# Halved first loads, paired bias products, expert banks taken over in parts, and a new common order

## Chip, cores and metric

One core of a Trainium2 chip runs the kernel; seven cores are idle. The metric is device time in microseconds (us) of one execution, as the median of several runs. TensorE multiplies matrices, VectorE and ScalarE do elementwise work and empty the PSUM banks, GpSimd (POOL in the profile) takes powers and some elementwise work, and SyncE (SP) issues every DMA.

## The reference

Eight sequences of 375 tokens with 128 channels pass through five layers; all arithmetic is fp32. In short:

```
h = 10 * conv15(x) / sqrt(window sum of x*x) + bias           # 361 tokens, 64 channels
h = h + attention(layernorm(h))                               # softmax over axis 1
h = h + selected_ffn(layernorm(h))                            # half of the tokens, gelu, weighted
h = h + linear_state(layernorm(h))                            # scan over tokens, decay 0.97
h = h + mixture(layernorm(h))                                 # 8 experts, 64 -> 256 -> 64, top 2 of 8
```

In the mixture each expert e normalises its input, scales it by ln_g[e] and shifts it by ln_b[e], multiplies by W1[e], adds b1[e], applies gelu, multiplies by W2[e] and adds b2[e]. The shift by ln_b is folded into the first bias: the kernel works out W1[e].T @ ln_b[e] + b1[e] once, and calls the result b1f.

## The kernel before

The eight sequences are four pairs, 0 to 3. The two sequences of a pair lie in the two 64-row halves of the partitions, or in two PSUM banks, and the 361 tokens (padded to 363) in three tiles of 121. For each pair n there are three groups of steps. An.* is the front: the squares of x (sq), the convolution in two halves for each sequence (conv0a, conv0b, conv1a, conv1b; 8 passes each), the window sums (win), their division (combine), normalisation, attention (t1, proj, sc0 to sc2, exp, values, pv, v), and the selected ffn (t2, router, up0, up1, ffn_down, rank, fback, norm2). Bn.* is the linear state layer (t3, dx, usum, denoms, carry, gram, linear, t4, dy, embed, eback) and the gates of the mixture (norm5, x5, split, t5, logits, ex, gate, gT, gA, gB, gC). Xn.u is the first product and gelu of half an expert (16 units of a pair), Yn.e the second product of an expert, Zn.e its gate and sum, XFn the end of a pair. S.* is set-up work: S.band rounds a constant, S.bias works out b1f, S.w0 to S.w7 scale W1 on GpSimd.

The list ORDER is the common order. Every engine walks it from start to end and emits its own part of each step, so each engine executes in that order, strictly, and semaphores join them. A step is "late" on an engine whenever what stands ahead of it in the list waits. For example ScalarE meets A1.sq ahead of A0.conv1b, and VectorE meets S.bias ahead of A0.values.

SP issues the loads in the order written in its block: the convolution weights, xT of pair 0, x_nat of pair 0, the rest of pack 0, xT of pair 1, pack 1, x_nat of pair 1, packs 2 and 3, then x of the pairs 2 and 3 when their buffers come free, and the four stores. xT holds x with channels in partitions, x_nat has 125 partitions of three tokens each. Pack 3 holds W1, W2 and the biases.

The front uses two banks of PSUM (A_BANKS), the linear layer three (B_BANKS), the first expert product two to six (UP_BANKS), the second one or two (DOWN_BANKS). A pair's expert units wait at unit 0 for every bank that the pair uses. Names of the profile: gate_room and hid_room are buffers that share their space with xT, x_nat, cs and others of pair 1, so a row may say gate_room for x_nat of pair 1; pack stands for constants, and also for prod and acc, which lie in the space of W1.

Of the kernel before, what the change touches and what calls it, by code (L numbers as in the profile page):

```python
# [65 lines left out]
TURN = (1, 1, 2, 3)  # L66
A_BANKS = ((0, 1), (2, 3), (0, 1), (0, 1))
B_BANKS = ((4, 5, 6), (2, 3, 7), (2, 3, 7), (2, 3, 7))
UP_BANKS = ((4, 5), (4, 5, 0, 1), (4, 5, 0, 1), (4, 5, 0, 1, 2, 3))
# [8 lines left out]
    B0.denoms A2.combine B1.dx1 B0.carry0 A2.norm0 B0.carry1 S.w2 S.w3 B1.usum A2.t1 A2.proj S.w4 B0.gram0 A2.sc0  # L78
    A2.sc1 B1.denoms S.w5 A2.sc2 B0.gram1 S.w6 S.w7 A2.exp B1.carry0 B1.carry1 A2.values B0.linear B1.gram0 A2.pv
    A2.v B1.gram1 B0.norm4 A3.sq A2.norm1 B1.linear A2.t2 B0.t4 A2.router B0.dy0 B1.norm4 B0.dy1 A2.up0 B0.embed  # L80
    A2.up1 A2.rank B0.eback B1.t4 B1.dy0 B1.dy1 B0.norm5 B0.twice6 A2.ffn_down B1.embed B1.eback B0.x5 B0.split
    A2.fback B0.t5 B0.logits A3.conv0a B0.ex B1.norm5 B1.twice6 B0.gate B1.x5 A3.conv0b A3.conv1a B1.split B0.gT
    B0.gA B1.t5 B0.gB B1.logits B1.ex A3.conv1b B1.gate B0.gC X0.0 A3.win A2.norm2 A3.combine A3.norm0 B1.gT X0.1
    Z0.0 B1.gA X0.2 B1.gB Y0.0 B1.gC X0.3 B2.t3 Z0.1 X0.4 A3.t1 B2.dx0 B2.dx1 Y0.1 B2.usum X0.5 A3.proj X0.6 Y0.2
    A3.sc0 B2.denoms A3.sc1 B2.carry0 X0.7 A3.sc2 A3.exp X0.8 B2.carry1 Z0.2 B2.gram0 B2.gram1 A3.values B2.linear
    B2.norm4 X0.9 A3.pv Y0.3 Z0.3 B2.t4 X0.10 B2.dy0 B2.dy1 A3.v B2.embed B2.eback A3.norm1 X0.11 Z0.4 B2.norm5 Y0.4
# [1364 lines left out]
```

## Time and profile before

| what | value |
|---|---|
| median of 3 runs | 370.08 us (368.03 to 370.27) |
| the profiled execution, whole | 369.2 us |
| its span, first to last instruction | 367.0 us |
| TensorE busy, share of the span | 313.8 us, 86% |
| VectorE, ScalarE, GpSimd busy | 210.7, 158.2, 107.9 us |
| mean granted TensorE clock | 0.881 |
| bytes moved by DMA | 9.67 MB |

A granted clock of 1.00 is 2.4 GHz, of 0.50 is 1.2 GHz. The times in rows count from the first instruction of the span. TensorE's matmuls overlap, so that a group's length is more than the sum of its distances; fp32 products count as two passes each.

### The profile page before, as it was taken

To read this page: it belongs to the slowest core of one execution; us is meant where nothing else is said; L and a number is where in the kernel's file an instruction comes from. 1 tells how busy PE (TensorE), PEld (TensorE's weight loads), DVE (VectorE), ACT (ScalarE), POOL (GpSimd) and SP (SyncE) were. 2 spreads that over 40 slices of the span, in tenths; PEclk is the share of its full clock that TensorE was granted. 3 is DMA by queue.
4 is the path that set the end of the run, shared out by engine and by line. 5 is a ranking of instruction groups with operands and counts; after the bars stand their busy time and mean duration, and the time that the engine had idled before them with its cause. 6 is when DMAs were issued, how large, how long until landed. Compare 5 with 4: busy or idle time off the path is not lost. (4 is left out here: it accounts for less than half of the span.)

```text
span 367.0 us, 4833 instructions
## 1 busy us (share of the span) xinstructions
PE 313.8 (86%) x1532; PEld 195.6 (53%) x1532; DVE 210.7 (57%) x811; ACT 158.2 (43%) x369; POOL 107.9 (29%) x128
## 2 busy tenths in 40 slices
...
DMA packets 2368, 9.67 MB, mean 26 GB/s; under 512 B 208, under 2 KB 692, under 8 KB 2088
## 3 DMA queue, kind: packets, MB, share of 16 engines
...
q14 instruction: 12, 0.10, 0.1%
...
## 5 line engine op out<-in xcount | busy, mean ns | idle before, releaser
L839 ACT ACTIVATE hid_room<-PS,b1f 128x363 f32<-128x363 f32 x128 | 62.6, 565 | 33.3 <-PE PS L659 28.0
L1255 POOL TENSOR_TENSOR roots<-roots,mhalf 121x6 f32<-121x6 f32 x24 | 34.9, 1453 | 98.9 <-DVE roots L893 69.6
L659 PE MATMUL PS<-x5T,w1s 128*128 128x364 f32 x256 | 55.7, 354 | 0.9 <-ACT gate_room L825 0.9
L659 PEld LDWEIGHTS PS<-x5T,w1s 128*128 128x128 f32 x256 | 42.4, 195 | 15.3 <-ACT hid_room L839 8.3
L674 PE MATMUL PS<-hid_room,pack 128*64 128x363 f32 x256 | 46.3, 486 | 0.6 <-DVE pack L1205 0.6
L1341 POOL TENSOR_TENSOR pack<-pack 128x363 f32<-128x363 f32 x28 | 24.0, 856 | 60.7 <-DVE pack L1205 60.5
L1205 DVE SCALAR_TENSOR_TENSOR pack<-PS,pack,gate_room 128x363 f32<-128x363 f32 x32 | 18.9, 592 | 38.9 <-PE PS L674 38.9
L396 PE MATMUL PS<-xT,pack 128*128 128x364 f32 x96 | 35.4, 530 | 5.5 <-DMA xT<-in_x_T 5.5
L396 PEld LDWEIGHTS PS<-xT,pack 128*128 128x128 f32 x96 | 20.3, 216 | 18.4 <-issue 10.0
L674 PEld LDWEIGHTS PS<-hid_room,pack 128*64 128x64 f32 x256 | 16.4, 138 | 20.2 <-issue 15.8
L1260 POOL TENSOR_TENSOR columns_a<-columns_a,mhalf 121x6 f32<-121x6 f32 x4 | 5.6, 1398 | 47.8 <-DVE columns_a L922 47.8
L754 ACT ACTIVATE probs<-probs,columns_a 121x361 f32<-121x361 f32 (+1 forms) x18 | 9.9, 551 | 16.8 <-DVE columns_a L968 16.8
L562 PE MATMUL PS<-u 128*121 128x363 f32 (+2 forms) x72 | 16.7, 388 | 0.0
L562 PEld LDWEIGHTS PS<-u 128*121 128x121 f32 x72 | 12.2, 192 | 6.0 <-issue 1.8
L377 PE MATMUL PS<-vT,pack 64*128 64x363 f32 x48 | 13.6, 516 | 0.8 <-DVE u L1107 0.7
L455 PE MATMUL PS<-gq,xnT 64*121 64x361 f32 (+1 forms) x36 | 10.5, 581 | 4.3 <-DVE columns_a L961 4.3
L878 DVE BATCH_NORM_STATS2 stats<-res 121x6 f32<-121x64 f32 x96 | 13.7, 212 | 0.6
L825 ACT ACTIVATE gate_room<-PS 128x363 f32<-128x363 f32 x32 | 12.9, 483 | 1.8 <-PE PS L639 1.8
L883 DVE BATCH_NORM_AGGREGATE moments<-stats 121x2 f32<-121x6 f32 x144 | 12.3, 154 | 2.5
L396 PE MATMUL PS<-gate_room,pack 128*128 128x364 f32 x32 | 12.3, 543 | 0.0
L961 DVE CUSTOM_DVE_ANT_0 probs<-PS,pack 121x361 f32<-121x361 f32 (+1 forms) x18 | 8.3, 489 | 5.1 <-PE PS L455 2.9
L930 DVE CAST sqs<-sq 125x6 fp32r<-125x6 f32 x4 | 0.7, 166 | 18.0 <-ACT xnat L730 10.6
...
## 6 DMA issues: line engine op xcount, KB each, us to landing
...
```

What stands on the lines that cost most here:

```text
L377: return mm(dst[:, 0:TT], w[rows_of(h), 128 * c:128 * (c + 1)], src[rows_of(h), :], start=True, stop=True)
L396: last = mm(bank[:, 0:TT + 1], conv_w[:, 2 * D * k:2 * D * (k + 1)], xT[:, h, 2 * k:2 * k + TT + 1], start=(k == 0), stop=(k == TAPS - 1))
L562: last = mm(gram_bank(pair)[n][0:TP, at_col:at_col + w], z[:, h, c, tok(i)], z[:, h, c, TP * i:TT], start=(c == 0), stop=(c == HC - 1))
L659: last = mm(PS[banks[k % len(banks)]][:, 0:TW], w1s[:, part, e, 128 * c:128 * (c + 1)], x5T[pair % 2][:, h, :], start=(part == 0), stop=(p ...
L674: last = mm(PS[banks[e % len(banks)]][rows_of(h), 0:TT], w2[:, HC * e + c, :], hid[:, e % 2, h, c, :], start=(c == 0), stop=(c == HC - 1))
L825: act(gateB[pair % 2][:, e, :], b_bank(pair)[(2 + e) % 3][:, 0:TT], ACT.Copy).then_inc(ac["gB"], 1)
L839: act(hid[:, e % 2, h, c, :], PS[banks[k % len(banks)]][:, 0:TT], ACT.Gelu, bias=b1f[:, HC * e + c:HC * e + c + 1]).then_inc(ac["hid"], 1)
L878: last = V.bn_stats(st[:, q, :], source(q))
L883: last = V.bn_aggr(mv[n][k][:, q, :], st[:, q, :])
L1205: V.scalar_tensor_tensor(prod[:, e % 2, :], PS[banks[e % len(banks)]][:, 0:TT], eb2[:, e:e + 1], gateB[pair % 2][:, e, :], ALU.add, ALU.mu ...
L1255: P.tensor_tensor(s["rstd"][:, :], s["ve"][:, :], mhalf[0:TP, :], ALU.pow).then_inc(ln_rs[n], 1)
L1341: P.tensor_tensor(acc[:, (e + 1) % 2, :], acc[:, e % 2, :], prod[:, e % 2, :], ALU.add).then_inc(po["acc"], 1)
```

## The change

- Loads. The convolution weights and xT of pair 0 come in halves, interleaved, each with a semaphore of its own; xT of every pair comes one sequence at a time. x_nat and the stores are cut into the partitions 0 to 111 and the rest (13 or 9). x_nat of pair 1 goes ahead of pack 1. Two small loads put ln_b (bTb) into both row halves.
- Bias products. S.bias becomes S.b0 to S.b3, of two experts each; the two products of an expert take the two row halves of W1 (which holds a copy in each) and the banks 6 and 5. VectorE adds b1 once for each of the two banks, in S.b3.
- Expert banks. UP_BANKS lists a bank for each of the 128 products. A product waits for the last user of its own bank alone; the first 8 products of pair 1 use the banks 4 and 5 and the first 8 of pair 3 the banks 4, 5, 0 and 1, and the rest the wider sets.
- ORDER is new as a whole. Among what moves: A1.sq behind A0.norm0 (from ahead of A0.conv1b), A1.win behind A0's scores, A2.sq ahead of A0.sc1, A1.win and A0.values ahead of S.b3, A1.fback ahead of B0.dx0, X1.0 ahead of B2.gA, X3.0 to X3.3 ahead of B3's gates.
- Some pairs of semaphores become one that counts to two, and a set-up step k with dummy products is written that no entry of ORDER names.

```
-UP_BANKS = ((4, 5), (4, 5, 0, 1), (4, 5, 0, 1), (4, 5, 0, 1, 2, 3))
+EARLY = 8
+UP_BANKS = tuple([(4, 5)[k % 2] for k in range(32)] + [(4, 5)[k % 2] for k in range(EARLY)]
+                 + [(4, 5, 0, 1)[k % 4] for k in range(32 - EARLY)] + [(4, 5, 0, 1)[k % 4] for k in range(32)]
+                 + [(4, 5, 0, 1)[k % 4] for k in range(EARLY)] + [(4, 5, 0, 1, 2, 3)[k % 6] for k in range(32 - EARLY)])
...
-    A0.sq S.band A0.conv0a A0.conv0b A0.conv1a A1.sq A0.conv1b A0.win A0.combine A0.norm0 A1.conv0a A1.conv0b
-    A1.conv1a A0.t1 A1.conv1b A0.proj A1.win A0.sc0 A0.sc1 A0.sc2 A1.combine S.bias A0.exp A1.norm0 A1.t1 A0.values
-    A0.pv A1.proj A0.v S.w0 A1.sc0 A1.sc1 A0.norm1 A1.sc2 A0.t2 A1.exp A0.router A0.up0 A1.values A1.pv A0.up1
-    A0.ffn_down A0.rank A0.fback A1.v A1.norm1 A2.sq A2.conv0a A2.conv0b A2.conv1a A0.norm2 A1.t2 A1.router A1.up0
-    B0.t3 A1.up1 A1.rank B0.dx0 A1.ffn_down A1.fback A1.norm2 B0.dx1 A2.conv1b B0.usum B1.t3 S.w1 B1.dx0 A2.win
...
-    B2.ex A3.up1 A3.rank Y0.7 B2.gate Z0.7 A3.ffn_down A3.fback A3.norm2 B2.gT B2.gA B2.gB B2.gC X1.0 XF0 B3.t3 X1.1
...
+    A0.sq A0.conv0a S.band A0.conv0b A0.conv1a A0.conv1b A0.win A0.combine A0.norm0 A1.sq A1.conv0a A1.conv0b
+    A1.conv1a A0.t1 S.b0 A1.conv1b A0.proj A0.sc0 A2.sq A0.sc1 A0.sc2 S.b1 A1.win A0.exp A0.values S.b2 S.b3
+    A1.combine A1.norm0 A0.pv A0.v S.w0 A1.t1 A0.norm1 A1.proj A1.sc0 A0.t2 A1.sc1 A1.sc2 A1.exp A0.router A0.up0
+    A0.up1 A1.values A1.pv A0.ffn_down A0.rank A0.fback A1.v A2.conv0a A2.conv0b A2.conv1a A0.norm2 A1.norm1 A1.t2
+    B0.t3 A1.router A1.up0 A1.up1 A1.rank A1.ffn_down A1.fback B0.dx0 A1.norm2 B0.dx1 B0.usum S.w1 B1.t3 S.w2
+    A2.conv1b B1.dx0 B1.dx1 A2.win B0.denoms B0.carry0 A2.combine S.w3 B0.carry1 B0.gram0 S.w4 A2.norm0 B1.usum
...
+    A2.ffn_down A2.fback B0.split A3.conv0a B1.norm5 B1.twice6 B0.t5 B0.logits B0.ex B1.x5 B1.split A3.conv0b
...
+    B2.logits B2.ex Y0.6 Z0.6 B2.gate A3.up0 Z0.7 Y0.7 A3.up1 B2.gT A3.rank A3.ffn_down XF0 A3.fback A3.norm2 X1.0
+    B2.gA X1.1 B2.gB X1.2 Z1.0 B2.gC Y1.0 B3.t3 X1.3 B3.dx0 B3.dx1 X1.4 B3.usum Y1.1 Z1.1 X1.5 X1.6 X1.7 X1.8
...
+    B3.t5 Y2.3 B3.logits Z2.4 Z2.5 X2.10 X2.11 B3.ex B3.gate Y2.4 Z2.6 X2.12 X2.13 Z2.7 Y2.5 X2.14 X2.15 Y2.6 X3.0
+    X3.1 B3.gT Y2.7 B3.gA X3.2 X3.3 XF2 B3.gB Y3.0 Z3.0 Z3.1 B3.gC X3.4 Z3.2 X3.5 X3.6 Y3.1 Y3.2 X3.7 Z3.3 Z3.4 X3.8
...
-                sp.dma_start(AL[AHEAD[pair]]["xT"], x_T[:, pair * G:(pair + 1) * G, :]).then_inc(xT_in[AHEAD[pair]], 16)
+                for h in range(G):
+                    sp.dma_start(AL[AHEAD[pair]]["xT"][:, h, :], x_T[:, pair * G + h, :]).then_inc(xT_in[AHEAD[pair]][h], 16)
...
-                sp.dma_start(AL[AHEAD[pair]]["xnat"], x_nat[:, pair * G:(pair + 1) * G, :, :]).then_inc(x_in[AHEAD[pair]], 16)
+                for lo, hi in ((0, 112), (112, XP)):
+                    sp.dma_start(AL[AHEAD[pair]]["xnat"][lo:hi], x_nat[lo:hi, pair * G:(pair + 1) * G, :, :]).then_inc(x_in[AHEAD[pair]], 16)
...
-                sp.dma_start(out[:, pair * Q:(pair + 1) * Q, :], outb[0:TP, :, :]).then_inc(out_st, 16)
+                for lo, hi in ((0, 112), (112, TP)):
+                    sp.dma_start(out[lo:hi, pair * Q:(pair + 1) * Q, :], outb[lo:hi, :, :]).then_inc(out_st, 16)
...
-            sp.dma_start(pack_sb[0][:, 0:cw], packs[0][:, 0:cw]).then_inc(conv_in, 16)
-            load_xT(0)
+            for k in range(2):
+                sp.dma_start(pack_sb[0][:, cw // 2 * k:cw // 2 * (k + 1)], packs[0][:, cw // 2 * k:cw // 2 * (k + 1)]).then_inc(conv_in[k], 16)
+                sp.dma_start(AL[0]["xT"][:, k, :], x_T[:, k, :]).then_inc(xT_in[0][k], 16)
...
             load_xT(1)
+            load_xnat(1)
             sp.dma_start(pack_sb[1][:, :], packs[1]).then_inc(pack_in[1], 16)
-            load_xnat(1)
+            b_col = at["bT"][1]
+            for h in range(G):
+                sp.dma_start(bTb[rows_of(h), :], packs[3][0:D, b_col:b_col + EXP]).then_inc(pack_in[3], 16)
...
                 if n == 0:
-                    te.wait_ge(w1s_set, EXP)
                     te.wait_ge(ac["x5T"], G * pair + G)
-                    te.wait_ge(ac["gB"], EXP * min(NP, pair + 1))
-                    if pair == 1:
+                    if pair == 0:
+                        te.wait_ge(w1s_set, EXP)
+                        te.wait_ge(ac["gB"], EXP)
+                for c in range(HC):
+                    g = HC * (UNITS * pair + n) + c
+                    bank = UP_BANKS[g]
+                    before = [k for k in range(g) if UP_BANKS[k] == bank]
+                    if before:
+                        te.wait_ge(ac["hid"], before[-1] + 1)
+                    elif bank in A_BANKS[NP - 1]:
                         te.wait_ge(ve_s["fy"], NP)
...
+                    elif bank in B_BANKS[NP - 1]:
+                        te.wait_ge(ac["gB"], EXP * NP)
...
-                if part == "bias":
-                    te.wait_ge(pack_in[3], 16)
-                    for n in range(EXP * HC):
-                        e, c = n // HC, n % HC
-                        last = mm(PS[6][:, n:n + 1], w1[0:D, e, 128 * c:128 * (c + 1)], bT[:, e:e + 1], start=True,
-                                  stop=True)
+                if part[0] == "b" and part != "band":
+                    k = int(part[1:])
+                    if k == 0:
+                        te.wait_ge(pack_in[3], 48)
+                    for e in (2 * k, 2 * k + 1):
+                        for c in range(HC):
+                            last = mm(PS[6 - c][:, e:e + 1], w1[rows_of(c), e, 128 * c:128 * (c + 1)], bTb[rows_of(c), e:e + 1],
+                                      start=True, stop=True)
                     last.then_inc(b1f_mm, 1)
...
-                    dv.wait_ge(b1f_mm, 1)
-                    V.tensor_tensor(b1f[:, :], PS[6][:, 0:EXP * HC], b1, ALU.add).then_inc(b1f_set, 1)
+                    dv.wait_ge(b1f_mm, 4)
+                    for c in range(HC):
+                        V.tensor_tensor(b1f[:, c::HC], PS[6 - c][:, 0:EXP], b1[:, c::HC], ALU.add).then_inc(b1f_set, 1)
```

## Rows read from the trace of the kernel before

**Rows 1.** The span in four stretches: busy us (and instructions) by engine, granted clock.
```profile
0.00:100.00 100.00, 80.19 (x306) 48.60 (x308) 42.49 (x205) 28.83 (x90) 16.46 (x20) 0.78 0.23 79
100.00:200.00 100.00, 80.52 (x392) 51.09 (x389) 76.60 (x298) 30.15 (x73) 39.31 (x48) 0.85 0.03 8
200.00:300.00 100.00, 92.97 (x500) 58.43 (x500) 66.07 (x234) 57.52 (x120) 30.82 (x35) 0.95 0.01 3
300.00:367.00 67.00, 60.15 (x342) 37.45 (x338) 25.58 (x74) 41.74 (x87) 21.34 (x27) 0.98 0.03 9
```

**Rows 2.** Timeline of TensorE, 5 to 45 us: start, length, what, idle time before.
```profile
5.48 12.21 PE L396 MATMUL PS<-xT,pack 128*128 128x364 f32 x32 [5.48 <-DMA xT<-in_x_T]
...
21.90 1.96 PE L412 MATMUL PS<-sqs,bandr 125*121 125x4 f32 x9 [4.21 <-DVE sqs L932]
23.72 2.68 PE L426 MATMUL PS<-pack,cs 128*121 128x64 f32 x12
26.20 9.64 PE L396 MATMUL PS<-gate_room,pack 128*128 128x364 f32 x24
...
38.94 0.83 PE L445 MATMUL PS<-xnT,wqk 64*64 64x363 f32 x4
...
40.74 0.87 PE L455 MATMUL PS<-gq,xnT 64*121 64x361 f32 x4
...
43.77 1.87 PE L455 MATMUL PS<-gq,xnT 64*121 64x361 f32 x4 [0.31 <-DVE columns_a L961]
```

**Rows 3.** Timeline of ScalarE and VectorE, 18 to 32 us.
```profile
18.86 0.31 ACT L730 ACTIVATE gate_room<-gate_room 125x128 f32<-125x128 f32 x1 [5.56 <-DMA gate_room<-in_x_nat]
...
20.62 0.45 ACT L736 ACTIVATE cs<-PS 64x363 f32<-64x363 f32 x1
...
31.23 0.56 DVE L903 TENSOR_TENSOR xn<-xc,roots 121x384 f32<-121x384 f32 x1 [1.30 <-POOL roots L1255]
```

**Rows 4.** Stretches of the first loads; last three columns granted clock, DMA share, GB/s.
```profile
2.00:22.50 20.50, 12.81 (x35) 7.71 (x36) 1.75 (x6) 5.54 (x27) 0.00 (x0) 0.94 0.98 328
22.50:30.50 8.00, 8.00 (x27) 6.20 (x28) 3.57 (x22) 0.00 (x0) 2.56 (x3) 0.51 0.32 132
```

**Rows 5.** Timeline of TensorE, 45 to 110 us.
```profile
48.20 6.98 PE L709 MATMUL PS<-pack 64*128 64x1 f32 x32
...
56.87 3.50 PE L465 MATMUL PS<-probs,vv 121*64 121x363 f32 x12
...
82.52 0.56 PE L373 MATMUL PS<-pack,gq 128*121 128x128 f32 x3 [0.76 <-ACT gq L772]
83.01 0.85 PE L474 MATMUL PS<-pack,gate_room 64*121 64x64 f32 x12
83.79 7.61 PE L396 MATMUL PS<-xT,pack 128*128 128x364 f32 x24
...
105.35 1.45 PE L531 MATMUL PS<-u,pack 128*64 128x363 f32 x8
```

**Rows 6.** Timeline of ScalarE and VectorE, 46 to 57 us.
```profile
46.99 0.60 ACT L754 ACTIVATE probs<-probs,columns_a 121x361 f32<-121x361 f32 x1 [6.71 <-DVE columns_a L968]
...
55.29 0.17 DVE L1243 TENSOR_TENSOR b1f<-PS,pack 128x16 f32<-128x16 f32 x1 [3.21 <-PE PS L709]
...
56.09 0.56 DVE L975 TENSOR_TENSOR vv<-xn,columns_a 121x384 f32<-121x384 f32 x1
```

**Rows 7.** Timeline of TensorE, 197 to 200 us, at full clock.
```profile
197.37 1.02 PE L412 MATMUL PS<-sqs,bandr 125*121 125x4 f32 x9
198.25 1.46 PE L426 MATMUL PS<-pack,cs 128*121 128x64 f32 x12
```

**Rows 8.** One stretch: busy us by engine (columns as in Rows 1).
```profile
247.00:268.00 21.00, 15.25 (x68) 7.78 (x65) 16.94 (x70) 12.98 (x24) 7.48 (x8) 0.87 0.00 0
```

**Rows 9.** Timeline of TensorE, 267 us.
```profile
267.43 1.58 PE L659 MATMUL PS<-x5T,w1s 128*128 128x364 f32 x4
```

**Rows 10.** Timeline of SP, the first DMA issue.
```profile
0.72 0.41 SPq L339 DMA_DIRECT2D pack<-in_pack  x1
```

More of the change, by code:

```diff
@@ L77 @@
-    B0.t3 A1.up1 A1.rank B0.dx0 A1.ffn_down A1.fback A1.norm2 B0.dx1 A2.conv1b B0.usum B1.t3 S.w1 B1.dx0 A2.win
[L78 to L86, printed above, removed]
@@ new lines @@
+    A2.t1 A2.proj B0.gram1 A2.sc0 S.w5 B1.denoms A2.sc1 A2.sc2 S.w6 S.w7 A2.exp B1.carry0 B0.linear A2.values A3.sq
+    B0.norm4 B1.carry1 B1.gram0 A2.pv A2.v B0.t4 B1.gram1 B0.dy0 A2.norm1 B1.linear A2.t2 B0.dy1 A2.router A2.up0
+    B1.norm4 B0.embed A2.up1 A2.rank B0.eback B1.t4 B1.dy0 B1.dy1 B0.norm5 B1.embed B1.eback B0.twice6 B0.x5
+    A2.ffn_down A2.fback B0.split A3.conv0a B1.norm5 B1.twice6 B0.t5 B0.logits B0.ex B1.x5 B1.split A3.conv0b
+    A3.conv1a B1.t5 B0.gate B1.logits B0.gT B1.ex B0.gA B0.gB B0.gC B1.gate X0.0 B1.gT A3.conv1b B1.gA X0.1 A3.win
@@ new lines @@
+    B1.gB A2.norm2 A3.combine B1.gC A3.norm0 Z0.0 X0.2 B2.t3 X0.3 B2.dx0 B2.dx1 Y0.0 A3.t1 B2.usum X0.4 X0.5 A3.proj
+    Y0.1 A3.sc0 Z0.1 B2.denoms A3.sc1 X0.6 B2.carry0 A3.sc2 Z0.2 A3.exp Y0.2 X0.7 B2.carry1 B2.gram0 B2.gram1
+    A3.values B2.linear Y0.3 A3.pv X0.8 Z0.3 B2.norm4 B2.t4 X0.9 B2.dy0 B2.dy1 A3.v B2.embed X0.10 B2.eback X0.11
+    Y0.4 Z0.4 B2.norm5 X0.12 A3.norm1 Y0.5 X0.13 X0.14 A3.t2 B2.twice6 Z0.5 B2.x5 B2.split X0.15 A3.router B2.t5
+    B2.logits B2.ex Y0.6 Z0.6 B2.gate A3.up0 Z0.7 Y0.7 A3.up1 B2.gT A3.rank A3.ffn_down XF0 A3.fback A3.norm2 X1.0
@@ L387, in conv @@
                 bank, xT = a_bank(pair)[h], AL[AHEAD[pair]]["xT"]
+                if pair == 0 and h == 0:
+                    te.wait_ge(conv_in[half], 16)
                 if half == 0:
-                    if pair == 0:
-                        te.wait_ge(conv_in, 16)
                     if pair >= 2:
```

78 lines of the change are left out of this document (37 added, 41 removed).

## Prediction

> **What bounds the kernel now.** I read the span in hundreds of microseconds first [rows 1]. TensorE is busy 313.8 of 367.0 us, so it is the engine that everything else feeds, but not evenly: the first 200 us hold 39.3 us without a matmul, at a mean granted clock of 0.78 and 0.85; the last 167 us hold 13.9 us, at 0.95 and 0.98 [rows 1]. The back is near what TensorE can do, and time is to be had in front. VectorE reaches 76.6 of 100 us only in the second hundred.
>
> Next I read TensorE's own timeline [rows 2]. The 32 convolution passes of pair 0 start at 5.48, when the whole conv pack and both rows of xT are in, and end at 17.69. Then nothing until 21.90: A0.win needs the copy of conv1's bank, and ScalarE's copy stood behind A1.sq, whose data came at 18.86, so it ran at 20.62 [rows 3]. Behind this gap the granted clock is 0.5, that is 1.2 instead of 2.4 GHz [rows 4]: A0.win takes 1.96, A0.combine 2.68, and 24 passes of A1's convolution 9.64 [rows 2], where the same work at the full clock takes 1.02, 1.46 and 7.61 [rows 5, 7].
>
> The next knot is S.bias: 32 passes in 6.98 us [rows 5]. VectorE's add behind it stood ahead of A0.values in VectorE's queue, waited 3.21 us for TensorE and began at 55.29; vv followed at 56.09 [rows 6]. The exponentials began at 46.99 [rows 6]; six of 0.5 to 0.6 end near 50.4. So A0.pv began at 56.87 [rows 5], some 5 us after its data could have been there.
>
> **The change part by part.** The profiled execution took 369.2 us, 2.2 above its span and 0.9 below the median of 370.08; I sum against 369.2.
>
> *First loads halved.* TensorE now needs half the conv pack and one row of xT, 445 KB instead of 890. At 328 GB/s [rows 4] the other half is 1.4 us of transfer. SP needs about 0.41 us for an issue [rows 10], and the two pieces wanted are its first two. Bounds are 0 and 1.4; I take 1.05, a start at 4.4, since the first issue and its latency remain. Seven more issues stand ahead of the last pack, some 3 us in all; the data engines are full to 22.5 us [rows 4], so they don't wait for an issue.
>
> *x_nat in 112+13.* From 2.0 to 22.5 the data engines are 0.98 busy; from 22.5 to 30.5 only 0.32, at 132 instead of 328 GB/s [rows 4]. 0.32 of 16 is five engines, and 8 us at 132 GB/s are 1.06 MB, near the 1.15 MB of three x_nat loads of 125 rows: I read this as the part of x_nat that five engines drag behind. Spread evenly, the last pack and all ahead of it, 7.0 MB, land by 2.0 + 21.4 = 23.4 us. What depends on it is S.b0, which waits for this pack on TensorE with A1.conv1b and A0.proj queued behind. TensorE reaches S.b0 at 27.9 (below), so an even spread costs nothing, and the latest landing, 30.5, costs 2.6 us. I take 0, as 23.4 is well clear. (The Trainium skill, "DMA: Bandwidth & Descriptors", Rules for kernel authors, speaks against such a split: two transfers to disjoint partition ranges serialise, so one shouldn't bother. By that the pack would land as late as now, which is the last rival below; the row of 0.32 speaks for the split.)
>
> *A1.sq behind A0's copies.* Convolution of pair 0: 4.4 + 12.2 = 16.6. The copy takes 0.5 to 0.6, so A0.win starts at 17.2 instead of 21.90. With the gap gone I take the full clock: A0.win 1.02, combine 1.46, A1's 24 passes 7.6, end at 27.2 against 35.84. The normalised x of pair 0 follows A0.win's end by 7.9 us (23.86 to 31.79, [rows 2, 3]), at 26.1, so A0.t1 isn't late. A0.t1 0.8 (to 27.9 or so), S.b0 0.6, A1.conv1b 2.5, A0.proj 0.8: 31.9 against 39.77. A1.win no longer stands ahead of A0.sc0: 32.4 against 40.74 [rows 2], **8.3 us** gained. If the clock falls all the same, 3.9 of it is lost.
>
> *A2.sq ahead of A0.exp.* ScalarE needs about 2 us for it (six of 0.3, as in [rows 3]), VectorE 0.4 behind it, between the scores. The scores last 6.2 us from A0.sc0 to the first exponential [rows 2, 6], with ScalarE idle, so it costs 0 while x_nat of pair 2 is in by 32.4; with 30.5 as the latest [rows 4], it is.
>
> *Bias products in pairs.* They are still 32 passes, but neighbours use other row halves and other banks, in four groups. The 64-row A1.v takes 0.85 for 12 passes in alternate halves, 0.071 each [rows 5]; the 128-row combine 0.122 [rows 7]. I scale the 0.218 of S.bias by that ratio to 0.127: 4.1 us instead of 6.98, eight of its passes in the earlier stretch. Bounds are no gain and half. (The Trainium skill, "TensorEngine Tiling (Array Packing)", Key Properties, says that changing the tiling mode drains TensorE, and four groups make two more changes than one; at one pass of 0.22 us each the sum would be 0.4 worse. A1.v of 64 rows ends at 83.86 and the 128-row convolution starts at 83.79 [rows 5], so I charge nothing.)
>
> A0's scores last 4.9 us on TensorE [rows 2] and now end at 37.3. Then S.b1 1.0, A1.win 2.0, S.b2 and S.b3 2.0, A1.combine 2.7, all at half clock: A0.pv at 45.1. Its vv, now ahead of S.b3 on VectorE, is ready at 43.0 (32.4 + 6.2 + 3.4 of exponentials + 0.9). Against 56.87 this is 11.8 us. From A0.pv to A0.fback it is 25.7 us now [rows 5]; in the new order A1.pv (as long as A0.pv, 3.50) stands between up1 and ffn_down. A part of it lies beside ScalarE's evaluation of up1; I charge 1.9, bounds 0 and 3.5, so A0.fback is at 72.6 instead of 82.52, 9.9 gained. Up to B0.usum, A2.conv1b (2.7) drops out, as it now comes behind, while B0.dx0 and ScalarE's copies of it, now behind A1.fback, come into line with about 3: 9.6, B0.usum near 96 instead of 105.35 [rows 5]. **I carry 9.0**; bounds 8 and 11.8.
>
> *Expert banks in parts.* X1.0 stood behind A3.norm2 and all of B2's gates, at 267.43 [rows 9]. From 247 to 268 TensorE is idle 5.75 us and VectorE busy 16.94 [rows 8]; VectorE's chain (gate, rank, fback, norm2) keeps its length. X1.0 to X1.2 and Y1.0 now come before B3.t3; two units of 0.75 and a Y of 1.4 go into the idle time: 2.9, **3.0 taken**, bounds 0 and 5.75. On banks 4 and 5 alone a unit waits for ScalarE's two evaluations, 1.0 instead of 0.75; four units, 1 us, hidden in the same idle time. X3.0 to X3.3 ahead of B3's gates fill short waits: **1.0**, bounds 0 and 2.
>
> *Stores.* Two issues instead of one, each 0.41 at most [rows 10], against more engines for the larger part. I take 0, bounds -0.4 and +0.4. The merged semaphores carry the same waits and cost nothing. The added k groups are named by no entry of the order.
>
> Sum: 9.0 + 3.0 + 1.0 = 13.0; 369.2 - 13.0 = **356.2 us**.
>
> **The rivals.** *Given back in the middle.* VectorE's chain, 76.6 us in the second hundred [rows 1], could become the bound, if A1's ffn ahead of B0.dx0 delays B0's scan. Then half of the 9.0 is given back and with it all of the 4.0: 364.7. For it: VectorE is at its densest there. Against it: it still has 23 us idle, and an earlier start shifts both engines.
>
> *The new order also fills the middle.* From 100 to 200 us TensorE idles 19.5 us [rows 1], and A3.conv0a, for one, moves ahead of B0.t5 into such a wait. If a third is filled, 6.5 more: 349.7. The order holds far more moves than I can price one by one.
>
> *The cold clock, slower.* A TensorE that waits in more places is granted 1.2 GHz for longer. The mean of [rows 1] is 0.881, so 87 us at half. To undo 13.0 and be slower by 1% (3.7) it must lose 16.7, and a microsecond at half loses half: 33 us more, a mean of 0.84 or below. Its place is the second hundred, 0.85 now. It then gives 373. Against it: the stretch behind 17 us should gain clock.
>
> *The split does nothing.* If 112 rows don't spread, S.b0 waits to between 28 and 30.5: 356.3 to 358.8.
>
> **How the numbers follow.** The forecast, 350 to 362: 0.60; the split doing nothing 0.04; the middle filled, 343 to 350, 0.16; given back, 363 to 368, 0.14, of which 0.06 within 1%; the cold clock 0.06. Faster by over 1% 0.88, within 1% 0.06 (about what a measurement of this kernel can tell from no change), slower 0.06. The range is 345 to 366: it takes in the forecast's bounds and most of both neighbours, and leaves out the cold clock, the last of the given back and the lowest part.
>
> **What would show it.** First pass near 4.4; A0.win near 17.2 at granted clock 1.0; data engines at rest by 26 us; A0.pv at 45; A0.fback at 72 to 73; B0.usum near 96; X1.0 ahead of B2's second gate group, with under 3 us idle there; a mean clock at or above 0.88. I am wrong if A0.fback comes early and X0.0 doesn't, if S.b0 is seen waiting, or if the mean clock falls.

## The result and the profile after

The changed kernel takes **358.38 us** as the median of four runs (357.01 to 358.51), against 369.05 (367.19 to 370.27) for four runs of the kernel before beside them: a ratio of 0.971, 95% interval 0.965 to 0.976. Its profiled execution took 358.5 us with a span of 356.3, 10.7 less than before, at a mean granted clock of 0.900 instead of 0.881. The forecast was 356.2, 13.0 less.

The span in the four stretches of [rows 1], with the same columns:

```profile
0.00:100.00 100.00, 82.92 (x328) 47.65 (x329) 46.23 (x226) 31.41 (x95) 20.69 (x25) 0.78 0.23 79
100.00:200.00 100.00, 84.60 (x406) 54.09 (x404) 77.69 (x301) 36.78 (x89) 40.96 (x48) 0.88 0.03 9
200.00:300.00 100.00, 92.37 (x515) 55.64 (x512) 67.59 (x219) 51.62 (x106) 27.65 (x32) 1.00 0.01 3
300.00:356.30 56.30, 50.85 (x291) 32.65 (x290) 22.33 (x68) 37.85 (x79) 19.48 (x24) 0.98 0.04 11
```

TensorE's busy time fell by 3.1 us (313.8 to 310.7) and its idle time by 7.6. The third hundred is now at the full clock throughout (0.95 before). TensorE's timeline in the head, answering to [rows 2, 5]:

```profile
4.00 12.44 PE L408 MATMUL PS<-xT,pack 128*128 128x364 f32 x32 [4.00 <-DMA xT<-in_x_T]
17.27 1.08 PE L423 MATMUL PS<-sqs,bandr 125*121 125x4 f32 x9 [0.83 <-DVE cs L957]
18.21 1.87 PE L437 MATMUL PS<-pack,cs 128*121 128x64 f32 x12
19.87 8.88 PE L408 MATMUL PS<-gate_room,pack 128*128 128x364 f32 x24
...
29.40 0.61 PE L725 MATMUL PS<-bTb,pack 64*128 64x1 f32 x8
...
33.98 0.87 PE L466 MATMUL PS<-gq,xnT 64*121 64x361 f32 x4 [0.57 <-ACT gq L744]
...
38.46 1.11 PE L423 MATMUL PS<-sqs,bandr 125*121 125x4 f32 x9
39.50 1.83 PE L725 MATMUL PS<-bTb,pack 64*128 64x1 f32 x16
41.26 2.70 PE L437 MATMUL PS<-pack,gate_room 128*121 128x64 f32 x12
43.89 3.08 PE L476 MATMUL PS<-probs,vv 121*64 121x363 f32 x12
...
72.56 0.56 PE L385 MATMUL PS<-pack,gq 128*121 128x128 f32 x3 [0.76 <-ACT gq L793]
...
96.05 2.69 PE L542 MATMUL PS<-u,pack 128*64 128x363 f32 x8 [0.56 <-ACT u L802]
```

The wait of 4.21 us ahead of A0.win is now 0.83, and S.b0 at 29.40 waits for nothing. The data engines in the stretches of [rows 4] (last three columns granted clock, DMA share, GB/s):

```profile
2.00:22.50 20.50, 17.67 (x58) 11.36 (x59) 3.44 (x16) 5.57 (x27) 1.62 (x2) 0.92 0.99 352
22.50:26.00 3.50, 3.50 (x13) 2.21 (x12) 2.06 (x14) 0.00 (x0) 1.58 (x1) 1.00 0.60 173
26.00:30.50 4.50, 4.50 (x26) 2.81 (x26) 0.83 (x4) 1.17 (x3) 0.00 (x0) 1.00 0.01 4
```

They are at rest by 26 us, where they had moved data to 30.5.

**Where the time went.** Landmarks mislead here, as the two orders have different steps behind and ahead of each. So I gave every matmul the length of its form at the full clock (the lowest tenth of that form's mean lengths over the traces), added these up along both traces (270 us in all), and cut both at the same sums, 50, 100, 140, 160 and 180. That gives six stages of equal TensorE work; the counts of TensorE's instructions agree within 2. Before:

```profile
0.00:100.40 100.40, 80.59 (x308) 48.61 (x308) 42.49 (x205) 28.83 (x90) 16.46 (x20) 0.78 0.23 79
100.40:176.60 76.20, 58.18 (x295) 36.01 (x294) 59.78 (x229) 19.46 (x51) 33.51 (x41) 0.85 0.04 11
176.60:224.20 47.60, 45.83 (x217) 28.93 (x216) 32.51 (x123) 27.39 (x61) 12.56 (x15) 0.92 0.00 1
224.20:244.80 20.60, 19.64 (x128) 12.89 (x128) 14.95 (x61) 10.22 (x23) 7.44 (x7) 1.00 0.00 1
244.80:275.80 31.00, 25.25 (x110) 14.61 (x108) 20.35 (x83) 20.36 (x38) 10.34 (x12) 0.83 0.02 7
275.80:367.00 91.20, 84.35 (x487) 54.51 (x483) 40.66 (x113) 51.98 (x108) 27.64 (x34) 0.99 0.03 7
```

After:

```profile
0.00:92.50 92.50, 75.98 (x309) 44.65 (x311) 42.19 (x208) 28.72 (x89) 16.84 (x20) 0.81 0.25 86
92.50:165.60 73.10, 61.22 (x294) 36.64 (x291) 61.20 (x230) 19.84 (x52) 34.19 (x41) 0.85 0.04 12
165.60:217.70 52.10, 47.00 (x215) 29.94 (x214) 34.23 (x124) 29.21 (x65) 13.79 (x16) 0.90 0.00 1
217.70:238.50 20.80, 20.07 (x128) 12.92 (x126) 14.51 (x60) 8.36 (x17) 5.85 (x5) 1.00 0.01 1
238.50:265.20 26.70, 20.96 (x110) 11.67 (x109) 21.23 (x83) 19.03 (x37) 10.31 (x11) 1.00 0.03 8
265.20:356.30 91.10, 85.51 (x485) 54.22 (x482) 40.48 (x112) 52.50 (x111) 27.79 (x36) 0.99 0.02 7
```

Second column minus third is TensorE's idle time. Stage by stage the change is -7.9, -3.1, +4.5, +0.2, -4.3 and -0.1, together -10.7. The first cut of the kernel before has a wait of 0.76 us right behind it, which could as well be counted to stage 1; the first change is then -8.7 and the second -2.3. Stage 2 has 6.1 us less idle time, and stage 3 has 3.3 more (5.1 against 1.8): steps that filled waits in stage 3 now fill them in stage 2. Stage 5, where X1 begins, is to be read closely: its idle time is the same (5.75 and 5.74). All its 4.3 us are busy time, 25.25 against 20.96 for the same 110 products, at a granted clock of 0.83 against 1.00. These are two single executions; which of the differences other traces repeat is told with e6 and e8.

All that ran (medians and ranges over every execution; ratio to the runs of the kernel before on the same chip; last two columns from the profiled execution):

| kernel | median us (range) | ratio, 95% interval | span | clock |
|---|---|---|---|---|
| after | 358.38 (357.01 to 358.51) | 0.971 (0.965 to 0.976) | 356.3 | 0.900 |
| e1, before, one step moved | 361.64 (359.83 to 362.51) | 0.987 (0.977 to 0.997) | 357.6 | 0.902 |
| e4, after, old order in the head | 357.18 (354.06 to 358.07) | 0.974 (0.963 to 0.985) | 355.5 | 0.905 |
| e3, after, new order in the head alone | 363.07 (360.38 to 372.24) | 0.989 (0.976 to 1.002) | 361.2 | 0.875 |
| e8, after, old order throughout | 362.02 (359.45 to 372.10) | 0.987 (0.980 to 0.994) | 369.9 | 0.864 |
| e5, after, old x_nat loads | 361.35 (359.15 to 363.35) | 0.989 (0.976 to 1.002) | 357.0 | 0.889 |
| e7, after, bias products not paired | 361.97 (358.25 to 362.30) | 0.987 (0.981 to 0.994) | 356.0 | 0.900 |
| e6, after, X1 behind B2's gates | 359.94 (358.57 to 363.27) | 0.986 (0.980 to 0.993) | 357.2 | 0.893 |
| e9, after, 9 dummy groups | 355.03 (350.48 to 401.97) | 0.959 (0.949 to 0.969) | 348.5 | 0.942 |
| e10, after, 15 dummy groups | 351.51 (349.59 to 361.85) | 0.968 (0.953 to 0.982) | 347.4 | 0.957 |
| e11, before, 9 dummy groups | 373.65 (369.79 to 380.55) | 1.023 (1.008 to 1.038) | 373.1 | 0.887 |
| e12, after, 4 dummy groups in the middle | 358.56 (353.97 to 359.00) | 0.980 (0.970 to 0.989) | 356.8 | 0.894 |
| e13, after, the groups of e9 and e12 | 359.98 (350.38 to 363.16) | 0.962 (0.955 to 0.968) | 348.2 | 0.942 |

The ratios leave out executions over 1.5% longer than the fastest of the same kernel on that chip, and the medians don't; the profiled execution of the kernel before (369.2 us) would be left out beside the experiments, where that kernel took 362.0 to 376.8, so differences from its trace come out larger than the ratios. The changed kernel itself was not run again beside the experiments, so its median is compared with theirs across chips. By the ratios, e9 and e13 are over 2% faster than the kernel before, as the changed kernel is.

### The profile page after: what moved, and what is told of

It reads as the page before. It is cut to its first block, busy times and chain, and to the rows that moved or that the text cites. A ratio compares the mean times of both kernels' runs of the same rounds, so it can differ in the third digit from the quotient of the medians.

```text
span 356.3 us, 4840 instructions
## 1 busy us (share of the span) xinstructions
PE 310.7 (87%) x1532; PEld 190.0 (53%) x1532; DVE 213.8 (60%) x812; ACT 157.7 (44%) x368; POOL 108.8 (31%) x128
## 4 chain that ended last, share of the span: by engine, by line
PE 61%; DVE 20%; issue 7%; ACT 6%; POOL 3%; DMA 1%; POOLq 0%; DVEq 0%; SPq 0%; ACTq 0%
PE PS L408 13%; PE PS L671 11%; PE PS L688 8%; PE PS L389 6%; PE PS L395 3%; PE PS L573 2%; PE PS L466 2%; POOL roots L1276 2%; DVE stats L898 2%; PE PS L649 2%; DVE probs L1035 2%; PE PS L377 2%; PE PS L437 2%; PE PS L542 2%; DVE probs L981 1%
## 5 line engine op out<-in xcount | busy, mean ns | idle before, releaser
L671 PE MATMUL PS<-x5T,w1s 128*128 128x364 f32 x256 | 56.6, 358 | 2.8 <-ACT hid_room L859 2.0
L688 PE MATMUL PS<-hid_room,pack 128*64 128x363 f32 x256 | 45.4, 479 | 0.0
L408 PE MATMUL PS<-xT,pack 128*128 128x364 f32 x96 | 34.6, 517 | 4.6 <-DMA xT<-in_x_T 4.0
L573 PE MATMUL PS<-u 128*121 128x363 f32 (+2 forms) x72 | 17.8, 403 | 0.1
L389 PE MATMUL PS<-vT,pack 64*128 64x363 f32 x48 | 14.8, 567 | 0.0
L389 PE MATMUL PS<-xnT,pack 64*128 64x363 f32 x24 | 8.4, 639 | 5.4 <-ACT hT L788 2.8
L466 PE MATMUL PS<-gq,xnT 64*121 64x361 f32 (+1 forms) x36 | 9.1, 474 | 3.5 <-DVE columns_a L981 2.9
L1104 DVE TENSOR_TENSOR_SCAN u<-PS,u 128x362 f32<-128x362 f32 x12 | 11.0, 957 | 0.4 <-PE PS L558 0.4
```

The lines of the kernel that those rows point to most:

```text
L389: return mm(dst[:, 0:TT], w[rows_of(h), 128 * c:128 * (c + 1)], src[rows_of(h), :], start=True, stop=True)
L408: last = mm(bank[:, 0:TT + 1], conv_w[:, 2 * D * k:2 * D * (k + 1)], xT[:, h, 2 * k:2 * k + TT + 1], start=(k == 0), stop=(k == TAPS - 1))
L466: mm(bank[h][0:TP, 0:SW[n]], xnT[rows_of(h), tok(n)], gq[rows_of(h), 0:SW[n]], start=True, stop=True).then_inc(pe["sc"], 1)
L573: last = mm(gram_bank(pair)[n][0:TP, at_col:at_col + w], z[:, h, c, tok(i)], z[:, h, c, TP * i:TT], start=(c == 0), stop=(c == HC - 1))
L671: last = mm(PS[bank][:, 0:TW], w1s[:, part, e, 128 * c:128 * (c + 1)], x5T[pair % 2][:, h, :], start=(part == 0), stop=(part == 1))
L688: last = mm(PS[banks[e % len(banks)]][rows_of(h), 0:TT], w2[:, HC * e + c, :], hid[:, e % 2, h, c, :], start=(c == 0), stop=(c == HC - 1))
```

## Experiments

My theory was that of the prediction: the head was late because A1.sq stood ahead of a copy, the new order removes that, and the rest of the new order keeps the lead and adds to it around X1. Rivals: the loads did it; the lead is eaten in the middle; the granted clock rather than the waits carries the time.

**e1: the kernel before, with one step moved.**

```
-    ... A0.conv1a A1.sq A0.conv1b A0.win A0.combine A0.norm0 A1.conv0a ...
+    ... A0.conv1a A0.conv1b A0.win A0.combine A0.norm0 A1.sq A1.conv0a ...
```

> The kernel before with one step moved: A1.sq behind A0.norm0 in the order, loads and all else as before. Theory of the prediction (the order caused the stall ahead of A0.win, and the lead is kept): A0.win starts at 18.3 instead of 21.90, its stretch runs at the full clock, A0.sc0 starts near 33.6 instead of 40.74, and the time falls by 6 to 7 us, to about 362.5. Rival (a lead this early is given back in the scores and S.bias): A0.win early all the same, but no more than 2 us at the end, 367 or above.

ScalarE's timeline shows the copy ahead of the squares, and TensorE's what follows:

```profile
18.22 0.47 ACT L736 ACTIVATE cs<-PS 64x363 f32<-64x363 f32 x1 [4.43 <-PE PS L396]
19.03 0.31 ACT L730 ACTIVATE gate_room<-gate_room 125x128 f32<-125x128 f32 x1 [0.34 <-DMA gate_room<-in_x_nat]
```

```profile
18.98 1.08 PE L412 MATMUL PS<-sqs,bandr 125*121 125x4 f32 x9 [0.79 <-ACT cs L736]
...
21.36 9.11 PE L396 MATMUL PS<-gate_room,pack 128*128 128x364 f32 x24
```

A0.win comes at 18.98 instead of 21.90, B0.usum at 99.0 instead of 105.35, X0.0 at 187.1 instead of 196.63, and the span is 9.4 shorter. The ratio, 0.987 (0.977 to 0.997), is some 4.7 us, so half of what the traces differ by. One word in the list gives a good part of what the whole change gives, and its lead is kept. The full clock that I expected behind A0.win didn't come: A1's 24 passes took 9.11 us and not 7.6. The theory of the order holds for this kernel.

**e4 and e3: the new order in one half only.** Both are the changed code, loads and paired products. e4 walks the old list up to B0.usum and the rest of the new one, e3 the new list up to B0.usum and the rest of the old one.

```
 ORDER, e4:  old list up to B0.usum, then what is left of the new list
 ORDER, e3:  new list up to B0.usum, then what is left of the old list
```

> The changed kernel's loads, bias products and banks, with the order before up to B0.usum (S.b0 to S.b3 together where S.bias stood) and the remaining steps in the changed order. Theory of the prediction (the head's lead comes from the order): the lead at B0.usum is mostly gone, 365 to 367. Rival (the new loads alone end the stall, since x_nat of pair 1 now comes ahead of pack 1 and A1.sq ahead of A0.conv1b waits for nothing): A0.win near 17.3 in this order too, with pairing another 3 us, 359 to 361.

> The changed kernel's loads, bias products and banks, with the changed order up to B0.usum and the remaining steps in the order before. Theory (the head is worth 9.3 us of the 10.7, the rest of the new order 1.4): about 360. Rival 1 (the new order loses 2 us in the middle, as the distance of A3.pv to B0.usum grew by 2.4): 357 or less. Rival 2 (the head's lead needs the new middle to be kept): 364 or more.

TensorE in the head of e4, with A1.sq in its old place:

```profile
16.89 1.08 PE L423 MATMUL PS<-sqs,bandr 125*121 125x4 f32 x9 [0.84 <-DVE cs L957]
...
19.91 10.13 PE L408 MATMUL PS<-gate_room,pack 128*128 128x364 f32 x24
...
42.02 3.58 PE L725 MATMUL PS<-bTb,pack 64*128 64x1 f32 x32
47.60 0.84 PE L377 MATMUL PS<-pack,gate_room 121*128 121x121 f32 x3 [2.01 <-DVE gate_room L923]
```

The stall is gone here too: with x_nat of pair 1 loaded earlier, A1.sq ran from 13.26 us and was done before the copy was due. A0.pv is 4.5 later than in the changed kernel (48.4 against 43.9), yet B0.usum comes at 96.0, X0.0 at 182.1 and the end at 355.5. My theory's 365 to 367 us missed; the median is 357.2, below the rival's range too. So the stall has two sufficient cures, A1.sq behind the copies or earlier data, and the change makes both; what the new order does for the head beyond them doesn't reach B0.usum. Nor is it seen at equal work: the first 309 products take 92.2 us in e4 and 92.5 in the changed kernel.

Two stages of e3, cut as above and with the same columns:

```profile
168.70:216.50 47.80, 46.09 (x216) 29.02 (x216) 32.47 (x119) 27.68 (x64) 13.26 (x16) 0.93 0.00 1
...
237.00:270.00 33.00, 27.09 (x112) 15.15 (x112) 19.83 (x83) 20.31 (x37) 9.83 (x11) 0.79 0.02 6
```

With the old remainder stage 3 takes 47.8, as before (47.60), and the stretch where X1 begins 33.0, again at a low clock, 0.79. By this trace the give-back in stage 3 and the gain in stage 5 both belong to the new remainder; e8 and e6 show how far that holds.

**e8: the old order throughout, with the new loads, pairs and semaphores.**

```
 ORDER, e8:  old list, S.bias replaced by S.b0 S.b1 S.b2 S.b3
```

> The changed kernel's code (loads, paired products, banks) with the order before throughout, S.b0 to S.b3 together where S.bias stood. Theory (the loads end the stall as well as the order does, and the changed order behind B0.usum is worth 5 us or so, as the run with the new head and the old remainder lost that): B0.usum near 96, time 361 to 364. Rival (the order behind B0.usum is worth little, as the one moved step alone gave 361.6 with the old order): 357 to 359.

With e3 and e4 this makes a table of medians, of the executions that the ratios count: old head and old remainder 361.0, new head and old remainder 362.8, old head and new remainder 357.2, both new 358.4. The new remainder is worth 3.8 to 4.4 us; the new order of the head nothing, given these loads (it costs 1.2 to 1.7, less than the ranges can tell).

The profiled execution of e8, whose stage 3 has the old order and no dummy product, shows what that stage can take:

```profile
169.00:224.20 55.20, 53.44 (x216) 34.57 (x216) 32.57 (x123) 28.68 (x61) 12.58 (x15) 0.77 0.00 1
```

Its idle time is 1.76 us, much as in the other traces with the old remainder (1.7 to 1.8), but the clock is 0.77 instead of 0.92 and the stage is 7.6 us longer than in the kernel before. So the 3.3 us more idle time in stage 3 belong to the new remainder, and the 4.5 us of its length aren't shown to: with the old one the stage took 47.6 to 55.4 us from trace to trace.

**e5: the old loads of x_nat in the changed kernel.**

```
-                for lo, hi in ((0, 112), (112, XP)):
+                for lo, hi in ((0, XP),):
...
-            load_xnat(1)
             sp.dma_start(pack_sb[1][:, :], packs[1]).then_inc(pack_in[1], 16)
+            load_xnat(1)
```

> The changed kernel with the loads of x_nat as before: one piece of 125 rows, pair 1 behind pack 1. Order and all else as changed. Theory of the prediction (the order hides the late loads): A0.win near 17.3, S.b0 waits for the last pack by 0 to 2.6 us, the data engines run on to 30, time within 0 to 2.6 us of the changed kernel, 358 to 361. Rival (the loads made the lead): 363 or more.

```profile
22.50:30.50 8.00, 7.99 (x37) 4.91 (x36) 2.68 (x14) 1.17 (x3) 1.58 (x1) 1.00 0.40 157
```

The tail of the loads is back to 30.5 us at a share of 0.40, but nothing waits for it: A0.pv 44.0, B0.usum 96.0, span 357.0. That is the mirror of e4. The medians, which were not taken side by side, differ by 3.0 us in favour of the new loads, the profiled executions by 0.7; between these I can't decide. No run undoes the halved first loads alone; the first pass starts at 4.0 to 4.1 us in the changed kernel, e4, e5 and e8, and at 5.5 to 5.6 in the kernel before and e1.

**e7: bias products in both banks but one row half.**

```
-     w1[rows_of(c), e, 128 * c:128 * (c + 1)], bTb[rows_of(c), e:e + 1],
+     w1[rows_of(0), e, 128 * c:128 * (c + 1)], bTb[rows_of(0), e:e + 1],
```

> The changed kernel with all bias products on the first row half; groups, banks and places in the order stay. Theory of the prediction (neighbours in other row halves take 0.127 us a pass at half clock instead of 0.218, and they stand ahead of A0.pv): the 16 passes of S.b2 and S.b3 take 3.3 to 3.5 us instead of 1.83, A0.pv comes 1.5 to 2.5 us later, the time up by 1.5 to 2.5. Rival (the exponentials set A0.pv): S.b2 and S.b3 longer all the same, time within 0.5 us.

```profile
40.47 3.57 PE L725 MATMUL PS<-bTb,pack 64*128 64x1 f32 x16
```

A pass of the last sixteen takes 0.223 us (3.57 / 16); paired, in the same place at the same half clock, 0.114 (1.83 / 16). A0.pv comes 2.7 later and B0.usum 2.4, but X0.0 stands at 182.6 (183.2 in the changed kernel, 181.4 to 181.7 in e12 and e5, which are paired too) and the span at 356.0. So half of the 2.4 us or more is given back before X0.0, and none is left at the end. By the medians the pairing is worth 3.6, but e7's own executions lie between 358.25 and 362.30; that the pairing shortens the whole isn't shown.

**e6: X1.0 to X1.2, Z1.0 and Y1.0 back behind B2's gates.**

```
-    A3.norm2 X1.0 B2.gA X1.1 B2.gB X1.2 Z1.0 B2.gC Y1.0 B3.t3
+    A3.norm2 B2.gA B2.gB B2.gC X1.0 X1.1 X1.2 Z1.0 Y1.0 B3.t3
```

> The changed kernel with the early start of pair 1's experts undone in the order: X1.0, X1.1, X1.2, Z1.0 and Y1.0 stand behind B2.gC again. Theory of the prediction (the early start is worth 3.0 us): X1.0 near 262 instead of 254.9, B3.t3 no earlier than now, time up by 2 to 4 us, and granted clock 0.5 returns near 260. Rival (VectorE's chain sets B3.t3 anyway and the units fit elsewhere): under 1 us.

```profile
237.40:266.60 29.20, 23.50 (x109) 13.04 (x109) 20.71 (x78) 19.30 (x37) 11.37 (x13) 0.88 0.02 7
```

Stage 5 takes 29.2 us with 5.70 idle, at a clock of 0.88. The idle time is 5.7 in all three kernels, and the half clock returns, as I expected. But it isn't shown to come from the place of the units: e12, whose order is that of the changed kernel here, has it too, and so has e5 (28.4 us at 0.88).

```profile
237.30:265.80 28.50, 23.66 (x110) 13.26 (x109) 21.28 (x83) 19.19 (x37) 11.31 (x13) 0.88 0.02 7
```

So the place of these units is worth 0.7 to 2.5 us in the stage; the span shows 0.9, the medians 1.6, against the 2 to 4 that I expected. The new remainder as a whole is clear of such differences: stage 5 takes 30.8 to 33.0 us at a clock of 0.79 to 0.83 in the five traces with the old one (before, e1, e3, e8, e11), and 26.7 to 28.5 at 0.88 to 1.00 in the eight with the new one and the units early.

**e9 and e11: does the clock carry the time?** The half clock still covers most of 44 to 72 us in the changed kernel. e9 puts nine groups of the written but unused dummy products into the waits there, three products of 448 columns each, whose result nobody reads; e11 puts the same groups at the same steps of the kernel before.

```
+    S.k0 behind A0.pv, S.k1 behind A0.v, S.k2 behind A1.t1, S.k3 behind A1.proj,
+    S.k4 behind A0.t2, S.k5 behind A1.sc2, S.k6 S.k7 S.k8 behind A0.up0
```

> The changed kernel with nine groups of three products that nothing reads, put into the waits of TensorE between A0.pv and A0.up1 (44 to 66 us), where the granted clock is 0.5. Theory (the half clock there is caused by the waits and costs about 4 us up to A0.fback): clock 1.0 through most of 46 to 70, A0.fback near 69 instead of 72.6, time down by 2 to 4 us. Rival (latencies of ScalarE and VectorE set the pace): the clock rises, A0.fback moves by under 1 us, time the same or up to 2 us longer.

> The kernel before, nothing changed but the same nine groups of dummy products behind A0.pv, A0.v, A1.t1, A1.proj, A0.t2, A1.sc2 and A0.up0; nothing of the change itself. If the waits between A0.pv and A0.fback bring the half clock in any order of the steps: A0.pv stays at 56.9, A0.fback comes 2 to 4 us early (78.5 to 80.5), B0.usum at 100 to 103, and the whole at 0.985 to 0.99 of the kernel before. If the gain of the nine groups belongs to the new order alone: within 1% of the kernel before, B0.usum at 105.

From A0.pv to A0.fback, first the changed kernel, then e9:

```profile
43.90:72.50 28.60, 21.17 (x79) 9.99 (x78) 16.59 (x82) 10.60 (x24) 6.04 (x6) 0.60 0.00 1
```

```profile
43.70:69.70 26.00, 21.98 (x106) 11.72 (x105) 16.55 (x80) 10.58 (x24) 6.06 (x6) 0.90 0.00 1
```

27 products more, and the stretch is 2.6 us shorter, at a clock of 0.90 instead of 0.60; the clock stays up, B0.usum comes at 90.2 (96.05), and the span is 348.5. In these two executions the groups are worth 5.9 us at B0.usum. The other 1.9 of the spans' 7.8 isn't theirs by these traces: from B0.usum to X0.0 e9 takes 85.3 us and the changed kernel 87.2, but e5 and e6, without any group, take 85.8 and 85.1. The gain isn't had each time: of the 20 executions of e9, e10 and e13, ten took 349.6 to 353.4 us, nine 359.3 to 363.2, and one 402. The kernel before from A0.pv to A0.fback, with the same groups and without:

```profile
58.40:84.30 25.90, 21.14 (x100) 11.30 (x100) 12.61 (x59) 10.11 (x25) 4.48 (x5) 0.90 0.00 1
```

```profile
56.90:82.50 25.60, 19.33 (x76) 8.07 (x76) 12.68 (x59) 10.58 (x26) 4.27 (x5) 0.65 0.00 1
```

The clock rises there as well (0.90 against 0.65), but the stretch isn't shorter: TensorE's idle time falls by 1.5 us and its busy time grows by 1.8, where e9 has 3.4 and 0.8. A0.pv comes 1.6 later, mostly as the group behind A1.t1 stands ahead of it, and B0.usum at 105.9 instead of 105.35. The ratio is 1.023, and my expectation of a gain of 1 to 1.5% there was wrong: filled waits raise the clock where they are, and don't shorten a stretch by themselves. But the loss isn't shown to come from the groups. It lies in stage 3, some 95 us behind the last of them, and e8 has that stage as long without any (55.20 at 0.77):

```profile
174.80:230.20 55.40, 53.60 (x218) 34.81 (x216) 32.68 (x123) 28.64 (x61) 12.58 (x15) 0.77 0.00 1
```

**e10: six more groups, in the head.**

```
+    S.k0 behind A0.conv1b, S.k9 behind A0.proj, S.k10 behind A2.sq, S.k11 behind A0.sc1,
+    S.k12 behind S.b1, S.k13 behind S.b3; A0.pv has S.k14
```

> The kernel after with the nine groups of dummy products of the run before this one (all now present again) and six more groups of three, put behind A0.conv1b, A0.proj, A2.sq, A0.sc1, S.b1 and S.b3, where TensorE waited 0.3 to 0.8 us and the granted clock fell to half from about 36 to 48 us. If waits set the clock and the clock sets the length of this stretch: full clock from 17 to 47 us, A0.pv at 40.5 to 42 instead of 43.7, and the span at 345 to 347. If ScalarE and VectorE set the length of the scores, the groups (0.6 to 0.9 us each) only lengthen it: A0.pv at 43.7 to 45, span 348 to 350.

A0.pv comes at 43.8, as in e9 and after, though the clock is full to 40.9 us: TensorE is then in line with dummy products up to A1.combine, which runs at the half clock again.

```profile
34.90:40.90 6.00, 6.00 (x49) 4.92 (x50) 2.94 (x15) 1.86 (x7) 0.91 (x1) 1.00 0.00 1
40.90:47.70 6.80, 6.80 (x27) 4.43 (x27) 4.39 (x26) 1.93 (x8) 1.42 (x3) 0.50 0.00 0
```

The best execution takes 349.6, e9's 350.5.

**e12 and e13: is the half clock what stage 3 lost?**

```
+    S.k20 S.k21 behind B1.logits, S.k22 behind B0.gT, S.k23 behind B0.gC
```

> The kernel after with four groups of three dummy products (two behind B1.logits, one behind B0.gT, one behind B0.gC), where TensorE waits 1.51, 0.55 and 0.71 us between 176 and 183.2 us and then has the half clock to about 187 us. Nothing else is added. If the half clock behind these waits is what ate the 2.4 us between B0.usum and A3.pv: full clock to 190 us, X0.0 at 183 to 184, A3.pv at 221 to 222.3 instead of 223.1, span 354.3 to 355.5 instead of 356.3. If the loss lies with VectorE's chain or with more work in line, the groups give nothing or cost up to 1 us: A3.pv at 223 to 224.

> The nine groups of dummy products behind A0.pv to A0.up0 and the four groups behind B1.logits, B0.gT and B0.gC, in the kernel after. If each place gives its own: B0.usum at 90.2, X0.0 at 175.4 and A3.pv at 213.5 to 214.5 instead of 215.3, span 347 to 348. If they don't add up (the second place is paid for by later waits): A3.pv at 215 to 216, span 348.5 to 349.5.

Stretches of e12 around these groups:

```profile
176.00:178.00 2.00, 1.79 (x9) 1.17 (x9) 1.51 (x7) 1.01 (x4) 0.00 (x0) 1.00 0.00 0
178.00:180.00 2.00, 1.80 (x5) 1.15 (x5) 1.83 (x6) 1.99 (x7) 0.00 (x0) 0.73 0.00 0
180.00:182.00 2.00, 2.00 (x6) 1.71 (x6) 0.78 (x4) 1.98 (x3) 0.00 (x0) 0.50 0.00 0
```

The groups did fill the waits (1.79 and 1.80 of 2.00 busy), and the clock fell all the same at 179 us. A3.pv at 221.9 lies in what the theory expected, but B0.t5, ahead of every group, was already 2.1 earlier than after, so that the groups cost 0.9 from there; the span is 356.8. e13 agrees: from B0.t5 to A3.pv it takes 54.8 us (160.0 to 214.8), e9 without the middle groups 55.1 (160.2 to 215.3), within what executions differ by. That the half clock of 179 to 187 us is the loss of stage 3 isn't shown. What is shown is that the new remainder has 3.3 us more idle time there (e3, e8).

## Where the prediction was right and where it failed

**The head: right as a time, short in its cause, and 0.3 to 1.1 too large as a lead.** The first pass (4.00 for 4.4), A0.win (17.27 for 17.2), S.b0 without a wait, A0.fback (72.56 for 72.6) and B0.usum (96.05 for 96) came where the sum put them. Two misses inside it cancelled, which was luck: A1's 24 passes were taken at the full clock, 7.6, and took 8.88, as the clock was at 0.5 from 20 to 22 us (in e9, with the same instructions there, it stayed at 1.00 and they took 7.56); A0.sc0 came at 33.98 for 32.4. Then A1.win took 1.11 for 2.0 and the paired products less than 0.127 a pass, so A0.pv came at 43.89 for 45.1. I named A1.sq's place as the cause; e1 shows that it is one, and e4 that the earlier loads alone would have done. The step that failed is the carry: I took 9.6 at B0.usum and carried 9.0, having subtracted A2.conv1b there as a step that now comes behind. Its eight passes still have to be done; at equal work the lead is 7.9 (8.7 with the wait behind the cut).

**The middle: nothing was charged, and 1.4 was given back.** Stages 2 and 3 together are 1.4 slower than my 0 (2.2 with the wait behind the cut). That is less than stage 3 alone differs by from trace to trace with the old remainder (47.6 to 55.4), so I can't call it a loss of the order. The rival "given back in the middle" was too large (4.5 and the 4.0 besides), but its mechanism, VectorE's chain as the bound, is seen in one place. The longest wait of stage 3, which the profile puts down to nothing ("issue"), ends as VectorE has written the gates of pair 0:

```profile
176.00:178.20 2.20, 0.69 (x7) 0.63 (x7) 1.93 (x9) 0.08 (x1) 0.00 (x0) 1.00 0.00 0
177.82 0.21 DVE L1212 TENSOR_TENSOR gates<-gate,gates 121x48 fp32r<-121x48 f32 x1
178.13 0.47 PE L639 MATMUL PS<-pack,gates 121*32 121x121 f32 x3 [1.51 <-issue]
```

VectorE is busy 1.93 of these 2.20 us and TensorE 0.69, although over the whole stage VectorE is busy only 34.23 of 52.1. That A1's ffn delays B0's scan, as the rival had it, isn't seen. The rival that fills the middle is seen in stage 2, where the idle time fell by 6.1, with A3.conv0a now ahead of B0.t5; but stage 3 then lacked what had filled its waits.

**X1 early: 3.0 predicted, 4.3 in the stage, and for another reason.** I let two units and a Y "go into the idle time". The idle time stayed at 5.7 in the kernel before, after and in e6. What changed is that TensorE ran the same products at 2.4 GHz. So the check that I had written down, under 3 us idle there, fails while the gain appears: the step that failed is that the units fill idle time, and the 3.0 was near by luck. What raised the clock stays open, as e5 and e12 fall to the half clock there in the same order. (The Trainium skill, "TensorE: Matmul & The Clock Gate", HAM oscillation, describes how a long wait for a DMA throttles the array again, so that the products behind it start cold. The trace agrees in kind alone: in the kernel before the clock fell at 256 us, behind waits of 1.88 and 0.65 us, and in the changed kernel waits of 1.25 and 0.97 us in this stage left it at 1.00.)

**X3 early: 1.0 predicted, 0.1 measured** (stage 6, 91.2 and 91.1; e8, with the new banks and the old order, takes 92.2). **Stores: right.** Two issues of 0.71 together replace one of 0.29; from the issue to the end of the span it is 2.83 us against 3.01. **Bias pairs: 0.127 predicted, 0.114 measured** against the unpaired 0.223 in the same place, and 0.218 in [rows 5]; the drain that I had weighed and not charged isn't seen in 29.40 to 29.94, eight passes in 0.54 at the full clock.

**x_nat in two pieces: right.** The data engines rest by 26 us. What the Trainium skill says in "DMA: Bandwidth & Descriptors", Rules for kernel authors, is on two halves of the partitions that each go over all 16 data engines, and a load of 125 rows doesn't, so it was no argument against this cut. The same page, "Why a DMA increments its semaphore by 16 and not by 1", gives the reason: the number of data engines is the largest up to 16 that divides the rows, 5 for 125 and 16 for 112. The shares of 0.32 in [rows 4] and 0.40 in e5, where other transfers run too, fit five of 16.

The total, 10.7 for 13.0, is 7.9 - 1.4 + 4.3 + 0.1 with 0.2 lost in stage 4, where I had 9.0 + 3.0 + 1.0. That it comes so near is in part luck: the misses have both signs, and stage 3 alone differs by more than their sum of 2.3 from one trace to the next.
